# The experts' output bias: from a one-row matmul per output tile to a weighted add on VectorE

## The chip, the cores and the metric

The kernel runs on one core of a Trainium2 chip. The metric is the time of one execution on the device in microseconds; the number to be predicted is the median of several executions of the changed kernel. The trace is of one profiled execution of the kernel before, and its times count from the start of that execution's span.

## The reference

The program is one layer of a vision transformer on 64 images with 37 tokens each (36 patches and a class token) of width 192: patch embedding, attention with relative positions, and a mixture of eight experts. Only the last part matters here:

```python
logits = xf @ Wg                                   # T = 2368 tokens, 8 experts
topv, topi = jax.lax.top_k(logits, 2)
w = jax.nn.softmax(topv, axis=-1)
...                                                # each expert takes at most cap = 740 tokens, by priority
h = jax.nn.gelu(jnp.einsum('ecd,edh->ech', buf_e, W1) + b1[:, None, :], approximate=False)
out = jnp.einsum('ech,ehd->ecd', h, W2) + b2[:, None, :]
...
y_assign = out_flat[slot] * (w_ord * keep)[:, None]
y = jnp.zeros((T, C)).at[tok_rep].add(y_assign)
```

Each expert has 192 inputs, 768 hidden values and 192 outputs. b2, the output bias, is added to an expert's rows before they are weighted and added to the tokens' rows. The result is x + y, so what an expert adds to a token is w * (h W2 + b2).

## The kernel before, in words

The first 500 us hold the embedding, the attention, the ranking of the tokens, and a scatter of the tokens' rows into a buffer in DRAM with 740 rows for each expert. Then the eight experts follow one after the other, each of them spread over all engines. Buffers with two halves are indexed by p, the parity of the expert e.

Numbers are kept exact to about single precision by splitting each operand into a high and a low part of the type fp32r, and adding three products. The weights W2 stand in w2hl, whose two halves are the high and the low part (D = 192 columns each); the hidden values stand in hTh (high) and hTl (low), with the hidden index on the partitions in HC = 6 blocks. The 740 rows of an expert are NT = 6 tiles, five of 128 rows and one of 100.

What each engine does for expert e:

- SyncE (SP) issues the loads for the next expert in `load_next`: w1 (L532 to L535), w2 (L538), the rows (L547, L550), and the biases in `load_biases` (L542, L543). Before the loads of the biases it waits for s_hg and s_w2l. Instructions of SP run in their written order.
- TensorE runs `hidden` (L908, 60 matmuls, for each of the six blocks ten), then `expert_rows` for the next expert (L887, 12 transposes), then `results`: for each tile i a one-row matmul of the bias (L926), and for each of the six blocks c a matmul of the low hidden values with the high weights (L932, 192 columns) and one of the high hidden values with both halves of the weights (L934, 384 columns). Four PSUM banks serve the six tiles in turn, so the fifth tile waits (s_ye) until the first has been written out. `hidden` waits at its second block until all six tiles of the expert before are written out.
- ScalarE copies the high parts of the bias (L1086) and of w2 (L1087) once s_yp says that the last results are done, applies the Gelu (L1093, L1096), and copies the next rows (L1078) and the next w1 (L1073).
- VectorE runs `hidden_low` (low parts of the bias, L1482, of w2, L1483, and of the hidden values, L1488 and L1489), `rows_low` for the next expert (L1464, L1465), `results`, and `routing` for the next expert (weights wsel and destinations dsti). In `results` it waits for the gathered sums (s_acc), and then for each tile adds the weighted product of the high hidden values with the low weights to acc (L1501), and the rest of the product to that, which gives ye (L1508). Tiles 0 and 1, and 2 and 3, go in pairs; ahead of tile 2 stand the low parts of the next w1 (`w1_low`, L1458, L1459).
- GpSimd runs `expert`: it waits until all scatters of the expert before have landed (s_ys), gathers the six tiles of the tokens' running sums from `out` in DRAM into acc (L1642), and scatters each ye tile back to `out` as soon as it is written (L1648). These are indirect DMAs; GpSimd is busy while it issues each.

So the order of the work on each engine is written out by hand, and semaphores bind the engines to each other. The last action of the program is SP's wait for the last scatters.

Of the kernel before, what the change touches and what calls it, by code (L numbers as in the profile page):

```python
# [18 lines left out]
D = 192  # L19
# [71 lines left out]
def build(nc, x, ln1_g, ln1_b, W_lin, b_lin, ln2_g, ln2_b, pos_embedding, cls_token,  # L91
# [6 lines left out]
    with ExitStack() as ctx:  # L98
# [15 lines left out]
        eidx = sb("eidx", [128, E])  # L114
        one_row = sb("one_row", [1, 128])
        h_all = sb("h_all", [G, NG + 2, D])
        b1s = sb("b1s", [128, 2, HC])
        b2r = sb("b2r", [1, 2, D])
        first = sb("first", [128, 2, NT])
# [156 lines left out]
        w2hl = sb("w2hl", [128, HC, 2, D], F32R)  # L276
        b2hl = sb("b2hl", [1, 2, D], F32R)
        onesr = sb("onesr", [1, 128], F32R)

# [95 lines left out]
        s_ex = [sem(f"expert_rows_loaded{p}") for p in range(2)]  # L375
        s_eb = [sem(f"expert_biases_loaded{p}") for p in range(2)]
        s_w1r = sem("w1_loaded")
        s_w2r = sem("w2_loaded")
# [38 lines left out]
        def _(sp):  # L417
# [123 lines left out]
            def load_biases(e, p):  # L541
                sp.dma_start(b1s[:, p], b1[bass.ds(e, 1)].rearrange("a p c -> p (a c)")).then_inc(s_eb[p], 16)  # L542
                sp.dma_start(b2r[:, p], b2[bass.ds(e, 1)]).then_inc(s_eb[p], 16)  # L543

# [25 lines left out]
            def load_next(e, p, more):  # L570
# [7 lines left out]
                if more:  # L578
                    sp.wait_ge(s_di, e)
                    sp.wait_ge(s_xep, e)  # L580
                    load_rows(e + 1, 1 - p)
                    sp.wait_ge(s_hg, e * HC)
                    sp.wait_ge(s_w2l, e)
                    load_biases(e + 1, 1 - p)
# [13 lines left out]
        def _(pe):  # L598
# [314 lines left out]
            def results(e):  # L913
# [6 lines left out]
                for i in range(NT):  # L920
# [4 lines left out]
                    both = lambda w: w.rearrange("p a d -> p (a d)")  # L925
                    pe.matmul(PS[0:n, bank, 0:2 * D], onesr[:, 0:n], both(b2hl[:, :, :]), start=True, stop=False)  # L926
                    at = slice(128 * i, 128 * i + n)
                    for c in range(HC):
                        if i == 0 and c == HC - 1:
                            pe.wait_ge(s_hg, e * HC + HC)  # L930
                            pe.wait_ge(s_hl, e * HC + HC)
                        pe.matmul(PS[0:n, bank, 0:D], hTl[:, c, at], w2hl[:, c, 0, :], start=False, stop=False,  # L932
                                  skip_group_check=True)
                        last = pe.matmul(PS[0:n, bank, 0:2 * D], hTh[:, c, at], both(w2hl[:, c, :, :]),  # L934
                                         start=False, stop=(c == HC - 1))
                    last.then_inc(s_yp, 1)
# [17 lines left out]
        def _(act):  # L954
# [126 lines left out]
            def expert(e, p, i2, first):  # L1081
# [3 lines left out]
                act.wait_ge(s_eb[p], i2 * 32 + 32)  # L1085
                nc.scalar.copy(b2hl[:, 0, :], b2r[:, p, :])  # L1086
                nc.scalar.copy(w2hl[:, :, 0, :], w2r[:, :, :]).then_inc(s_w2h, 1)  # L1087
# [28 lines left out]
        def _(dve):  # L1116
# [10 lines left out]
            v.memset(onesb[:, :], 1.0)  # L1127
            v.memset(one_row[:, :], 1.0)
            v.memset(nhalf[:, :], -0.5).then_inc(s_setv, 1)
# [350 lines left out]
            def hidden_low(e, p):  # L1480
                dve.wait_ge(s_w2h, e + 1)
                v.tensor_tensor(b2hl[:, 1, :], b2r[:, p, :], b2hl[:, 0, :].bitcast(F32), ALU.subtract)  # L1482
                v.tensor_tensor(w2hl[:, :, 1, :], w2r[:, :, :], w2hl[:, :, 0, :].bitcast(F32), ALU.subtract  # L1483
# [8 lines left out]
            def results(e, p, i, more):  # L1492


                dve.wait_ge(s_acc, e * (16 * NT) + 16 * NT)
                for n in range(NT):
                    if more and n == 2:
# [13 lines left out]
            v.memset(w1l[0:64, 1, :].bitcast(F32), 0.0).then_inc(s_zw, 1)  # L1511
            v.tensor_copy(onesr[:, :], one_row[:, :])
            w1_low(0)
# [200 lines left out]
```

## Time and profile before

| | |
|---|---|
| three executions | 719.29, 717.29 and 719.85 us; median 719.29 |
| span of the profiled execution | 719.5 us; no other time is recorded for it |
| TensorE (PE) busy | 580.0 us, 81% |
| VectorE (DVE) busy | 447.2 us, 62% |
| ScalarE (ACT) busy | 270.7 us, 38% |
| GpSimd (POOL) busy | 250.6 us, 35% |

The span reaches from the first to the last instruction of the profiled execution. The experts fill it from about 501 us on. PE rows are matmuls and PEld rows the weight loads that belong to them. A value in square brackets at the end of a row is how long the engine had been idle before, and who ended the wait; "issue" stands where the profile shows no releaser.

### The profile page before, as it was taken

The numbers are of one execution on the slowest core, as the hardware profiler recorded it, in microseconds if no ns is written. First come the engines' busy times: TensorE is split into PE (matmuls) and PEld (weight loads), VectorE is DVE, ScalarE is ACT, GpSimd is POOL, SyncE is SP. The second block draws the span as 40 slices with busy tenths as digits, with TensorE's granted clock in tenths as the row PEclk, the third lists the DMA queues.
The fourth block names the chain that finished last, engine by engine and source line by source line (L and its number), as shares of the span: only waits on it lengthen the run. The fifth ranks groups of instructions, "written<-read, shape, count | busy, mean of one in ns | idle before, by whom it ended". The sixth has DMA issues, their size and how long they took to land.

```text
span 719.5 us, 13241 instructions
## 1 busy us (share of the span) xinstructions
PE 580.0 (81%) x4688; PEld 543.7 (76%) x4688; DVE 447.2 (62%) x996; ACT 270.7 (38%) x409; POOL 250.6 (35%) x237
## 2 busy tenths in 40 slices
PE   5978028999999999999975699201899999999993
PEld 5968018998998899889964699201788998999883
DVE  5828344777677767776775984200576676767661
ACT  1312034344244424442411990100635744663450
POOL 0248200101110110011002288684435655554553
PEclk9989559999999999999987555555799999999998
DMA  9799962210121012102205212124534454453110
GB/s 205 160 222 248 273 117 45 44 39 15 35 43 31 14 42 43 29 15 43 43 1 142 62 39 51 41 53 117 132 96 133 133 162 124 106 172 103 48 27 26
DMA packets 70372, 62.51 MB, mean 87 GB/s; under 512 B 33291, under 2 KB 59740, under 8 KB 69574
## 3 DMA queue, kind: packets, MB, share of 16 engines
q1 hardware_dynamic: 60102, 51.20, 29.7%
q0 software_dynamic: 10240, 10.93, 5.7%
q8 instruction: 17, 0.28, 0.2%
q14 instruction: 13, 0.11, 0.1%
HBM read 41.69 MB, written 22.42 MB: 89 GB/s over the span
## 4 chain that ended last, share of the span: by engine, by line
PE 54%; SPq 11%; issue 8%; POOL 7%; ACT 7%; DVE 7%; DMA 3%; DVEq 2%; POOLq 0%; ACTq 0%
PE PS L908 11%; PE PS L934 8%; POOL routed_rows L1625 6%; PE PS L713 5%; PE PS L690 5%; PE PS L932 5%; PE PS L669 4%; ACT wide L971 4%; PE PS L926 2%; SPq L464 2%; PE PS L704 2%; PE PS L706 2%; PE PS L705 2%; SPq L435 2%; PE PS L684 2%
## 5 line engine op out<-in xcount | busy, mean ns | idle before, releaser
L1536 POOL TENSOR_TENSOR rs<-ve,nhalf 111x1 f32<-111x1 f32 (+2 forms) x37 | 24.6, 665 | 279.8 <-DVE ve L1222 208.2
L934 PE MATMUL PS<-w2hl,hTh 128*128 128x384 f32 (+1 forms) x288 | 84.7, 356 | 0.0
L1625 POOL DMA_INDIRECT routed_rows<-xr_all,sloti x44 | 67.3, 1529 | 38.5 <-issue 38.5
L932 PE MATMUL PS<-w2hl,hTl 128*128 128x192 f32 (+1 forms) x288 | 77.2, 268 | 0.0
L1648 POOL DMA_INDIRECT out<-ye,dsti x48 | 49.6, 1034 | 64.8 <-DVE ye L1508 55.7
L1642 POOL DMA_INDIRECT acc<-out,dsti x48 | 58.1, 1211 | 40.1 <-issue 25.9
L908 PE MATMUL PS<-xeT,w1h 128*128 128x370 f32 x288 | 65.6, 336 | 3.5 <-issue 3.5
L932 PEld LDWEIGHTS PS<-w2hl,hTl 128*128 128x128 f32 (+1 forms) x288 | 53.6, 186 | 8.9 <-issue 8.9
L1489 DVE TENSOR_TENSOR hTl<-hf,hTh 128x740 fp32r<-128x740 f32 x48 | 44.6, 928 | 22.0 <-ACT hTh L1096 14.3
L908 PEld LDWEIGHTS PS<-xeT,w1h 128*128 128x128 f32 x288 | 51.7, 192 | 3.9 <-issue 3.9
L934 PEld LDWEIGHTS PS<-w2hl,hTh 128*128 128x128 f32 (+1 forms) x288 | 53.0, 184 | 0.4
L669 PE MATMUL PS<-xT,wh 128*128 128x222 f32 x264 | 46.7, 286 | 5.5 <-DVE xT L1236 5.5
L887 PE MATMUL PS<-ident,xe 128*128 128x128 f32 x96 | 12.7, 287 | 46.4 <-DMA xe<-routed_rows 46.4
L1093 ACT ACTIVATE hf<-PS,b1s 128x740 f32<-128x740 f32 x48 | 42.3, 881 | 18.8 <-PE PS L908 14.7
L908 PE MATMUL PS<-xeT,w1l 128*128 128x370 f32 x192 | 48.7, 335 | 0.0
L887 PEld LDWEIGHTS PS<-ident,xe 128*128 128x128 f32 x96 | 11.9, 152 | 46.7 <-DMA xe<-routed_rows 46.5
L669 PEld LDWEIGHTS PS<-xT,wh 128*128 128x128 f32 x264 | 37.8, 198 | 7.9 <-issue 7.8
L1501 DVE SCALAR_TENSOR_TENSOR acc<-PS,wsel,acc 128x192 f32<-128x192 f32 (+1 forms) x48 | 19.6, 416 | 34.8 <-PE PS L934 19.2
L628 PE MATMUL PS<-narrow 128*128 128x192 f32 x216 | 39.6, 336 | 0.0
L690 PE MATMUL PS<-wide 111*111 111x96 f32 x352 | 38.2, 269 | 0.0
L1464 DVE TENSOR_TENSOR xeT<-PS,xeT 128x740 fp32r<-128x740 f32 x8 | 7.4, 929 | 49.5 <-ACT xeT L1078 48.6
L1253 DVE SCALAR_TENSOR_TENSOR wide<-PS,ind,wide 111x296 f32<-111x296 f32 x66 | 34.6, 524 | 5.2 <-issue 1.9
(186 smaller groups left out, 1481.5 us busy)
## 6 DMA issues: line engine op xcount, KB each, us to landing
wide<-x SPq DMA_DIRECT2D x12, 576.0 KB, 14.0
w1r<-L_ffn_W SPq DMA_DIRECT2D x16, 384.0 KB
rel_scores<-wide SPq DMA_DIRECT2D x66, 73.0 KB
w2r<-L_ffn_W SPq DMA_DIRECT2D x8, 576.0 KB
routed_rows<-blank SPq DMA_DIRECT2D x1, 4508.0 KB, 25.8
xe<-routed_rows SPq DMA_DIRECT2D x8, 490.0 KB
w1r<-L_ffn_W SPq DMA_DIRECT2D x16, 192.0 KB
wide<-rel_scores SPq DMA_DIRECT2D x22, 111.0 KB, 2.3
```

The lines of the kernel that those rows point to most:

```text
L628: last = pe.matmul(PS[:, 4 + u % 4, 0:D], xTt[:, u % 2, c, :], W_cen[:, c, :], start=(c == 0), stop=(c == PC - 1))
L669: last = pe.matmul(PS[:, bank, (m % 2) * G2:(m % 2 + 1) * G2], lhsT, xT[:, b_, :], start=(nth == 0 and m % 2 == 0), stop=(nth == len(BLOCK ...
L690: last = pe.matmul(heads(4 - 2 * g, V)[:, j, :], pT[:, g, j * G:(j + 1) * G], v_sb[:, g, h * V:(h + 1) * V], start=(j % HB == 0), stop=Tru ...
L713: last = pe.matmul(PS[0:G, 2 * g + n, 0:HB * V], xT[:, b_, g * G:(g + 1) * G], (wh, wl)[w][:, b_, at:at + HB * V], start=(nth == 0), stop= ...
L908: last = pe.matmul(PS[:, hidden_bank(c) + n, 0:HALF], (w1h, w1l)[hl][:, b_, w], xeT[:, b_, n * HALF:(n + 1) * HALF], start=(nth == 0), sto ...
L932: pe.matmul(PS[0:n, bank, 0:D], hTl[:, c, at], w2hl[:, c, 0, :], start=False, stop=False, skip_group_check=True)
L934: last = pe.matmul(PS[0:n, bank, 0:2 * D], hTh[:, c, at], both(w2hl[:, c, :, :]), start=False, stop=(c == HC - 1))
L1093: last = nc.scalar.activation(hf[:, c % 2, :].rearrange("p (a n) -> p a n", a=2), src, ACT.Gelu, bias=b1s[:, p, c:c + 1])
L1489: v.tensor_tensor(hTl[:, c, :], hf[:, c % 2, :], hTh[:, c, :].bitcast(F32), ALU.subtract).then_inc(s_hl, 1)
L1625: p_.indirect_dma_start(xbuf, bass.IndirectOffsetOnAxis(ap=sloti[:, k, g:g + 1], axis=0), xr_all[:, g, :], None, bounds_check=E * CAP - 1, ...
L1642: p_.indirect_dma_start(acc[0:r, p, n, :], None, out, bass.IndirectOffsetOnAxis(ap=dsti[0:r, p, n:n + 1], axis=0), bounds_check=B * T - 1, ...
L1648: p_.indirect_dma_start(out, bass.IndirectOffsetOnAxis(ap=dsti[0:r, p, n:n + 1], axis=0), ye[0:r, p, n, :], None, bounds_check=B * T - 1, ...
```

## The change

The bias leaves TensorE. The one-row matmul of each tile goes, and with it the row of ones and the split of the bias into a high and a low part (two small instructions for each expert, one on ScalarE and one on VectorE). Instead the bias is loaded to all 128 partitions, and VectorE adds it, times the weight of each row, to the gathered sums in acc, six instructions for each expert, before the first result tile is taken up. A drain of VectorE follows them. SP's load of the next biases now waits for these adds (s_bu). In the result tiles the order of the two matmuls of a block is exchanged, so that the first one writes all 384 columns.

```diff
-        b2r = sb("b2r", [1, 2, D])
+        b2r = sb("b2r", [128, 2, D])
...
-                sp.dma_start(b2r[:, p], b2[bass.ds(e, 1)]).then_inc(s_eb[p], 16)
+                sp.dma_start(b2r[:, p], bc(b2[bass.ds(e, 1)], [128, D])).then_inc(s_eb[p], 16)
...
                     sp.wait_ge(s_hg, e * HC)
-                    sp.wait_ge(s_w2l, e)
+                    sp.wait_ge(s_bu, e)
                     load_biases(e + 1, 1 - p)
...
-                    pe.matmul(PS[0:n, bank, 0:2 * D], onesr[:, 0:n], both(b2hl[:, :, :]), start=True, stop=False)
                     at = slice(128 * i, 128 * i + n)
                     for c in range(HC):
                         if i == 0 and c == HC - 1:
                             pe.wait_ge(s_hg, e * HC + HC)
                             pe.wait_ge(s_hl, e * HC + HC)
-                        pe.matmul(PS[0:n, bank, 0:D], hTl[:, c, at], w2hl[:, c, 0, :], start=False, stop=False,
-                                  skip_group_check=True)
-                        last = pe.matmul(PS[0:n, bank, 0:2 * D], hTh[:, c, at], both(w2hl[:, c, :, :]),
-                                         start=False, stop=(c == HC - 1))
+                        pe.matmul(PS[0:n, bank, 0:2 * D], hTh[:, c, at], both(w2hl[:, c, :, :]),
+                                  start=(c == 0), stop=False, skip_group_check=True)
+                        last = pe.matmul(PS[0:n, bank, 0:D], hTl[:, c, at], w2hl[:, c, 0, :], start=False,
+                                         stop=(c == HC - 1), skip_group_check=True)
...
-                nc.scalar.copy(b2hl[:, 0, :], b2r[:, p, :])
...
-                v.tensor_tensor(b2hl[:, 1, :], b2r[:, p, :], b2hl[:, 0, :].bitcast(F32), ALU.subtract)
...
                 dve.wait_ge(s_acc, e * (16 * NT) + 16 * NT)
+                dve.wait_ge(s_eb[p], i * 32 + 32)
+                for n in range(NT):
+                    r = tile_rows(n)
+                    last = v.scalar_tensor_tensor(acc[0:r, p, n, :], b2r[0:r, p, :], wsel[0:r, p, n:n + 1],
+                                                  acc[0:r, p, n, :], ALU.mult, ALU.add)
+                last.then_inc(s_bu, 1)
+                dve.drain()
...
-            v.tensor_copy(onesr[:, :], one_row[:, :])
```

## Rows read from the trace of the kernel before

**Rows 1.** Busy time of each engine in the stretch of one expert.
```profile
core 0: us, PE busy (x) PEld busy (x) DVE busy (x) ACT busy (x) POOL busy (x), PEclk, DMA share, GB/s
559.30:584.20 24.90, 24.90 (x152) 22.64 (x151) 17.28 (x32) 13.09 (x15) 14.00 (x12) 1.00 0.42 115
```
**Rows 2.** The chain that ended last, one expert (start us, us, what).
```profile
559.36 10.11 PE PS L908 x60
569.47 1.27 PE PS L887 x12
...
584.23 10.11 PE PS L908 x60
```
**Rows 3.** Timeline of TensorE, one result tile of 128 rows.
```profile
577.51 0.44 PE L926 MATMUL PS<-b2hl,onesr 1*128 1x384 f32 x1
...
578.07 0.36 PE L934 MATMUL PS<-w2hl,hTh 128*128 128x384 f32 x1
...
579.50 0.36 PE L934 MATMUL PS<-w2hl,hTh 128*128 128x384 f32 x1
579.78 0.44 PE L926 MATMUL PS<-b2hl,onesr 1*128 1x384 f32 x1
```
**Rows 4.** Timeline of the weight loads at the start of that tile.
```profile
577.51 0.18 PEld L926 LDWEIGHTS PS<-b2hl,onesr 1*128 1x128 f32 x1 [0.18 <-issue]
577.88 0.19 PEld L932 LDWEIGHTS PS<-w2hl,hTl 128*128 128x128 f32 x1 [0.19 <-issue]
```
**Rows 5.** What L1501 waited for (us in total, times).
```profile
  DMA acc<-out,dsti: 5.8, 4
```
**Rows 6.** Timeline of GpSimd: experts 0, 2 and 3, and the last.
```profile
536.35 1.01 POOL L1648 DMA_INDIRECT out<-ye,dsti  x1 [0.92 <-issue]
...
586.08 1.01 POOL L1648 DMA_INDIRECT out<-ye,dsti  x1 [0.84 <-DVE ye L1508]
590.07 1.52 POOL L1642 DMA_INDIRECT acc<-out,dsti  x1 [2.98 <-issue]
...
598.18 1.08 POOL L1642 DMA_INDIRECT acc<-out,dsti  x1 [0.30 <-issue]
603.07 1.26 POOL L1648 DMA_INDIRECT out<-ye,dsti  x1 [3.80 <-DVE ye L1508]
...
606.46 0.98 POOL L1648 DMA_INDIRECT out<-ye,dsti  x1 [0.83 <-DVE ye L1508]
607.75 0.99 POOL L1648 DMA_INDIRECT out<-ye,dsti  x1 [0.30 <-issue]
...
685.54 1.01 POOL L1648 DMA_INDIRECT out<-ye,dsti  x1 [0.91 <-DVE ye L1508]
...
710.30 1.01 POOL L1648 DMA_INDIRECT out<-ye,dsti  x1 [0.91 <-DVE ye L1508]
```
**Rows 7.** Timeline of VectorE around the start of results, experts 0 to 3 and 7.
```profile
524.65 0.40 DVE L1501 SCALAR_TENSOR_TENSOR acc<-PS,wsel,acc 128x192 f32<-128x192 f32 x1
...
549.56 0.42 DVE L1501 SCALAR_TENSOR_TENSOR acc<-PS,wsel,acc 128x192 f32<-128x192 f32 x1
...
573.54 0.92 DVE L1465 TENSOR_TENSOR xeT<-PS,xeT 64x740 fp32r<-64x740 f32 x1
...
600.99 0.74 DVE L1501 SCALAR_TENSOR_TENSOR acc<-PS,wsel,acc 128x192 f32<-128x192 f32 x2 [1.66 <-DMA acc<-out,dsti]
601.80 0.74 DVE L1508 SCALAR_TENSOR_TENSOR ye<-PS,wsel,acc 128x192 f32<-128x192 f32 x2
...
698.57 0.42 DVE L1501 SCALAR_TENSOR_TENSOR acc<-PS,wsel,acc 128x192 f32<-128x192 f32 x1 [2.11 <-DMA acc<-out,dsti]
```
**Rows 8.** VectorE: two successive rows of the timeline, and a group by form.
```profile
561.49 0.34 DVE L1482 TENSOR_TENSOR b2hl<-b2r,b2hl 1x192 fp32r<-1x192 f32 x1
561.76 1.34 DVE L1483 TENSOR_TENSOR w2hl<-w2r,w2hl 128x1152 fp32r<-128x1152 f32 x1
...
L1352 DVE SCALAR_TENSOR_TENSOR tmp<-tmp,iota 111x176 f32<-111x176 f32 x2 | 0.7, 344 | 0.2
```
**Rows 9.** Timeline of SP: the load of w2 in experts 3 and 6.
```profile
588.52 0.39 SPq L538 DMA_DIRECT2D w2r<-L_ffn_W  x1
...
662.63 0.39 SPq L538 DMA_DIRECT2D w2r<-L_ffn_W  x1
```
**Rows 10.** Busy time and granted clock (PEclk) around TensorE's idle time after the attention.
```profile
364.00:368.10 4.10, 1.04 (x10) 0.85 (x8) 3.75 (x8) 1.52 (x3) 0.17 (x1) 1.00 0.00 0
368.10:370.00 1.90, 1.60 (x8) 1.34 (x8) 1.72 (x5) 0.23 (x2) 0.00 (x0) 0.58 0.00 0
372.00:374.00 2.00, 2.00 (x13) 2.00 (x12) 1.35 (x2) 0.00 (x0) 0.00 (x0) 0.50 0.00 0
374.00:378.00 4.00, 3.59 (x31) 3.38 (x30) 2.21 (x4) 0.37 (x1) 0.00 (x0) 0.85 0.00 0
```

More of the change, by code:

```diff
@@ L114, in build @@
         eidx = sb("eidx", [128, E])
-        one_row = sb("one_row", [1, 128])
         h_all = sb("h_all", [G, NG + 2, D])
         b1s = sb("b1s", [128, 2, HC])
-        b2r = sb("b2r", [1, 2, D])
+        b2r = sb("b2r", [128, 2, D])
         first = sb("first", [128, 2, NT])
@@ L276, in build @@
         w2hl = sb("w2hl", [128, HC, 2, D], F32R)
-        b2hl = sb("b2hl", [1, 2, D], F32R)
-        onesr = sb("onesr", [1, 128], F32R)
         xeT = sb("xeT", [128, 3, CAP], F32R)
@@ L376, in build @@
         s_eb = [sem(f"expert_biases_loaded{p}") for p in range(2)]
+        s_bu = sem("expert_output_bias_used")
         s_w1r = sem("w1_loaded")
@@ L1127, in _ @@
             v.memset(onesb[:, :], 1.0)
-            v.memset(one_row[:, :], 1.0)
             v.memset(nhalf[:, :], -0.5).then_inc(s_setv, 1)
```

## The prediction

> **What bounds the kernel now.** I read the page first, then the busy times of one expert's stretch, then the chain that ended last, then the engines one by one in that stretch. The change touches only the mixture of experts, which runs eight times at the end. In one expert's 24.9 us TensorE is busy all the time at full clock, VectorE 17.3 us, ScalarE 13.1, GpSimd 14.0 [rows 1]. The chain confirms it: from expert to expert it stays on TensorE, 10.11 us of hidden products and 1.27 us of transposes, and what is left of the 24.87 us from one start of L908 to the next, 13.49 us, is the result tiles [rows 2]. So at first sight a TensorE instruction taken out of the result tiles is time gained. I therefore ask what comes next when TensorE gets faster.
>
> There is a second ring. The running sums lie in DRAM: GpSimd gathers six tiles of them into acc for an expert only when all six scatters of the expert before have landed, VectorE may add only when all six gathers have landed, and GpSimd scatters only what VectorE has written. Nothing of that ring is TensorE's. In this trace VectorE waited for the gathers four times, 5.8 us in all [rows 5]: the ring is nearly as long as TensorE's round already. How long it is decides this forecast.
>
> **What is removed on TensorE.** Between two one-row matmuls lie 2.27 us; the six pairs (c = 0 to 5) take 1.43 us from the first to the last L934, five steps of 0.286, so 1.72 us with the sixth [rows 3]. The rest, 0.55 us, is the bias matmul: it and the matmul behind it each have their weight load start 0.18 to 0.19 us late instead of ahead [rows 4], and it itself streams 384 columns. In the new order 384- and 192-column matmuls still alternate, across the tile's edge too, so I take 1.72 us a tile. Six tiles (the sixth, of 100 rows, is as much shorter as now) save 6 x 0.55 = 3.3 us: TensorE's round becomes 24.87 - 3.3 = 21.6 us. Eight times that would be 26 us, 3.7% of the span. (Lower bound: the edge keeps one late weight load of 0.18 us; then 2.2 us a round.)
>
> **What is added on VectorE.** Six scalar_tensor_tensor of 128x192 from SBUF to SBUF and a drain, ahead of the first result tile and behind the wait for the gathers. The nearest rows: L1352, the same operation in SBUF with 176 columns, takes 344 ns; L1482, 192 columns in SBUF, takes 0.34 us, but the next instruction starts 0.27 us after it [rows 8]. So 5 x 0.28 + 0.36 + 0.07 for the drain = 1.83 us. Bounds: 1.7 us by the pitch alone, 2.2 us if nothing overlaps (6 x 0.36 + 0.07); I take 1.83, since back-to-back VectorE work does overlap in these rows. The Trainium skill ("VectorE: DVE Perf Modes", section on the TRN2 errata) gives an fp32 tensor_tensor (N + 151) cycles of 0.96 GHz: 357 ns here, near the duration of L1482, and speaks of small tiles paying it each time; six would be 2.14 us, and the end some 2.4 us later than in my sum. The trace's pitch is what I go by.
>
> Removed there: L1482 (0.27 us) and ScalarE's copy of the bias; both lie after the last ye of an expert, while the ring is in its scatters and gathers, which cover them. The same cover hides the copy of onesr. Cost or gain: nothing; without that cover 0.27 us a round.
>
> **The ring, term by term.**
> (a) From the end of an expert's last scatter issue (L1648) to the start of VectorE's first L1501 on gathered sums: for the last expert 685.54 + 1.01 = 686.55 to 698.57, 12.0 us; for expert 3 587.09 to 600.99, 13.9 us; for expert 1 at most 537.36 to 549.56, 12.2 us, where VectorE came late [rows 6, 7]. Over the seven rounds it is 14.0, 13.9, 12.5 and 12.0 us where VectorE waited, at most 12.2 in the other three: at most 12.7 us in the mean. I take 12.6. It consists of the landing of the last scatter (587.09 to 590.07), six gather issues to 599.26 and the landing of the last [rows 6].
> (b) The added work: 1.83 us.
> (c) From there to the end of the last scatter issue when VectorE doesn't wait for TensorE. In expert 3: first scatter 2.08 us after 600.99; the third waits for ye 2, which stands behind w1_low (L1458, L1459) on VectorE; the fourth starts at 607.75, 6.76 us after; two more steps of 0.99 + 0.30 and a last issue of 1.01: 10.35 us [rows 6, 7].
>
> Now the ring is 12.6 + 10.35 = 22.95 us, under TensorE's 24.87, and TensorE leads. With the change it is 12.6 + 1.83 + 10.35 = 24.8 us, and TensorE needs 21.6. **The ring takes over, at almost exactly the old round**: what TensorE is given, it waits out. It would wait at the fifth result tile, whose bank is free only when ye of the first tile is written, some 3 us a round.
>
> Is anything else late in the new round? Counted from the gathers' landing, ye 0 ends at 1.83 + 1.23 = 3.1 us (its scatter started 0.85 us after its end, 603.07 to 602.22), ye 2 by the same row of the third scatter at 1.83 + 4.7 = 6.5, and ye 3 and two tiles of L1501 and L1508, 0.82 us each, make the last ye 8.5 us [rows 6, 7]; TensorE's second hidden block waits for that, then 5/6 of 10.11 us, 1.27 us of transposes: its result tiles begin at 18.2 us. ScalarE's two copies and VectorE's rows_low (L1464, L1465) follow in 3.7 us (now 570.74 to 574.46, [rows 2, 7]), at 21.9 us; two result tiles are done then too. The gathers land at 24.8. So TensorE's side has 2.9 us to spare, and VectorE stands waiting for the gathers.
>
> **The moved wait on SP.** load_biases(e+1) waits for the added s_bu, the adds of expert e-1, in place of s_w2l. Behind it on SP stands the load of w1, which waits for w1_low of the same results call, later on VectorE than the adds: nothing behind it starts later. The bias has most of a round to arrive. The load grows from 0.8 KB to 98 KB in 128 pieces, eight times; it is issued after the gathers have landed, and 16 DMA engines are under half busy in this stretch [rows 1]. I cost it at nothing; if it pushed a scatter, it would be tenths of a microsecond.
>
> **The sum.** Expert 0: VectorE comes to its results at 524.65 [rows 7] as now, so its last scatter issue ends at 524.65 + 1.83 + 10.35 = 536.8 (now 537.36, [rows 6]). Six rounds of 24.8: 685.6. The last round has no w1_low: 12.6 + 1.83 + first scatter at 2.08, five steps of 1.3, last issue 1.0: 24.0 us, so 709.6, against 711.31 now [rows 6]. The tail behind it (to 719.5, 8.2 us) stays. That is -1.7 us on the profiled 719.5, or 717.8; the median of the runs, 719.29, lies 0.2 below that span: **717.6 us**. A measurement of this kernel can tell about 0.5%, 3.6 us, from no change.
>
> **The rivals.**
> *TensorE's saving arrives.* It asks for a ring under 22 us, so term (a) under 9.8 us; the shortest of seven is 12.0. Time then, 22.0 us a round with VectorE's own chain: 719.5 - 8 x 2.9 = 696. Chance 0.05.
> *The ring runs at its short rows.* Four of the seven rounds had (a) at 12.2 or less, and the adds may cost 1.7: 24.0 us a round, 0.8 less eight times: 711. For it: the two long rounds share their neighbourhood with weight and row loads, which may fall elsewhere. Chance 0.24.
> *The ring runs at its long rows: slower.* One mechanism: the scatters' and gathers' landing meets the loads of w1, w2 and the next rows, as it may have in experts 2 and 3, and (a) is 13.95 us each time, ring 26.1: 1.3 us more in seven rounds, 727. It decides from a ring of 25.5 us on. For it: VectorE now frees w2r's buffer (L1483) before the last scatter, not after it, so these loads start earlier against the scatters. Against: the load of w2 was issued 1.4 us after the last scatter in expert 3 and 1.0 us after it in expert 6 (588.52 and 662.63, [rows 6, 9]), and only expert 3 was long. Chance 0.15.
> *The clock falls.* After a stretch of 4.1 us in which TensorE worked 1.04, the granted clock went from 1.00 (2.4 GHz) to 0.50 (1.2 GHz), and was full again some 6 us later [rows 10]. If each wait of 3 us did that, 3 us of work are lost a round, as much as the spare 2.9 us; an 8 us low would cost 1.1 us a round in up to seven, 725. The Trainium skill ("TensorE: Matmul & The Clock Gate", "HAM oscillation") warns of just this, a wait in each round that puts every burst back to half rate; by it alone the low would come in every round, and the time be that of this rival. The one case in the rows came behind a longer lull than the wait forecast here, hence a chance of only 0.07 that it costs measurably.
>
> **How the numbers follow.** No change to speak of, 0.49: it is the sum with each term within its rows. Faster by over 0.5%: 0.05 + 0.24 = 0.29. Slower by over 0.5%: 0.15 + 0.07 = 0.22. The range 709 to 727 leaves out the first rival, the far half of the clock's, and something of either ring rival: about 2 in 10.
>
> **What the profile after would show.** Result tiles 1.72 us apart without a break in the first four; no weight load that starts late at a tile's edge; a gap of about 3 us on TensorE before the fifth tile; first L1501 behind six adds of 0.28 us pitch; VectorE waiting for the gathers in nearly every expert, not in four; rounds of 24 to 25.5 us. I am wrong if VectorE still waits for TensorE in the result tiles, if (a) differs from 12 to 14 us, or if the adds' pitch is 0.4 us.

## The result, and the profile after

The changed kernel takes 728.82 us (median of four executions, 728.15 to 734.18); the kernel before, timed beside it on the same chip, 718.81 us (717.29 to 719.85). The ratio is 1.016, 95% interval 1.0121 to 1.0198: slower by 1.6%. The profiled execution took 728.64 us, its span 726.8 us. In the runs below two slow executions, of over twice the time of the others (1552.31 us of `adds_and_matmul_w2low_late` and 1837.55 us of `by_tile_w2low_late`), are left out of the medians.

In what follows line numbers are those of the changed kernel. The adds are L1493; L1501, L1508, L1483, L1489, L934 and L932 of before are now L1502, L1509, L1477, L1483, L929 and L931; L1642 and L1648 kept their numbers. Mind that L1483 now means the low hidden values.

The page after: busy time, the granted clock in 40 slices, and the chain that ended last by engine.

```profile
PE 567.6 (78%) x4640; PEld 543.8 (75%) x4640; DVE 459.7 (63%) x1034; ACT 268.8 (37%) x401; POOL 251.2 (35%) x237
...
PEclk9989569999999999999975555555998989989897
...
PE 31%; DVE 14%; POOL 13%; issue 13%; DMA 10%; ACT 7%; SPq 6%; DVEq 3%; POOLq 1%; ACTq 0%
```

The 8s among the last eleven slices of the clock are new lows in the experts' part. TensorE is busy 12.4 us less than before, and in one expert's stretch of the same length as [rows 1] it now works 20.55 of 24.90 us:

```profile
559.30:584.20 24.90, 20.55 (x123) 19.95 (x122) 17.14 (x29) 10.83 (x13) 11.53 (x10) 0.90 0.36 98
```

So the matmuls did go, and the chain, which stayed on TensorE from expert to expert before [rows 2], has moved to VectorE, GpSimd and the transfers. The view of the waits says to whom (us in total, times, longest):

```profile
POOL acc L1642 <- DMA out<-ye,dsti: 23.4, 6, 5.7
DVE acc L1493 <- DMA acc<-out,dsti: 23.1, 6, 6.1
...
PE PS L929 <- DVE ye L1509: 20.9, 5, 6.0
DVE acc L1502 <- PE PS L931: 7.1, 6, 2.0
```

VectorE waits 23.1 us for the gathers where it waited 5.8 [rows 5]; TensorE waits 20.9 us for a bank that ye has to free; and GpSimd waits for the landing of its own scatters, up to 5.7 us at a time. The first of the four lines is the new thing: in before no such wait was over 3.0 us. In GpSimd's timeline it is the idle time ahead of the first gather (L1642) behind the last scatter (L1648):

```profile
559.36 2.04 POOL L1648 DMA_INDIRECT out<-ye,dsti  x1 [0.30 <-issue]
566.03 1.04 POOL L1642 DMA_INDIRECT acc<-out,dsti  x1 [4.63 <-DMA out<-ye,dsti]
...
587.81 1.01 POOL L1648 DMA_INDIRECT out<-ye,dsti  x1 [0.56 <-issue]
591.81 1.48 POOL L1642 DMA_INDIRECT acc<-out,dsti  x1 [2.99 <-issue]
...
613.01 2.09 POOL L1648 DMA_INDIRECT out<-ye,dsti  x1 [0.30 <-issue]
615.41 1.01 POOL L1648 DMA_INDIRECT out<-ye,dsti  x1 [0.30 <-issue]
622.09 1.04 POOL L1642 DMA_INDIRECT acc<-out,dsti  x1 [5.67 <-DMA out<-ye,dsti]
```

Two things are to be seen: a landing of 3 us in one round and of 4.6 and 5.7 us in two others, and in the long rounds one scatter issue of 2.0 us in place of 1.0. Beside them, SP's loads of w2 and VectorE's subtraction for its low half (L1477), in the same three rounds:

```profile
560.66 0.39 SPq L536 DMA_DIRECT2D w2r<-L_ffn_W  x1
...
590.22 0.39 SPq L536 DMA_DIRECT2D w2r<-L_ffn_W  x1
...
614.39 0.39 SPq L536 DMA_DIRECT2D w2r<-L_ffn_W  x1
```
```profile
559.16 1.35 DVE L1477 TENSOR_TENSOR w2hl<-w2r,w2hl 128x1152 fp32r<-128x1152 f32 x1
...
588.71 1.36 DVE L1477 TENSOR_TENSOR w2hl<-w2r,w2hl 128x1152 fp32r<-128x1152 f32 x1 [0.34 <-issue]
...
612.89 1.35 DVE L1477 TENSOR_TENSOR w2hl<-w2r,w2hl 128x1152 fp32r<-128x1152 f32 x1
```

Where L1477 runs beside a scatter issue (559.16 beside 559.36, 612.89 beside 613.01), that issue takes 2.0 us; at 588.71, when the last issue is nearly over (588.82), it does not. L1477 frees the buffer that SP's next load fills, so in the same rounds the load is issued before the last scatter issue has ended (560.66 before 561.40, 614.39 before 616.42), and the landing is long; at 590.22 it comes after, and the landing is short. All seven rounds sort themselves so: landing 5.24, 4.63, 5.67 and 3.40 us where the load came first, 2.99, 2.36 and 2.06 us where it came later or there was none. In before it was 2.02 to 2.98 us in all seven. In the long landing the DMA engines are nearly full (windows of the landing in one long and one short round; last columns clock, DMA share, GB/s):

```profile
561.40:566.00 4.60, 4.60 (x29) 4.60 (x29) 3.73 (x5) 3.40 (x5) 0.00 (x0) 1.00 0.89 251
588.80:591.80 3.00, 3.00 (x20) 3.00 (x19) 2.93 (x4) 2.19 (x3) 0.02 (x1) 1.00 0.27 50
```

The rest came as forecast in kind. The adds, and the first result behind them:

```profile
547.88 2.06 DVE L1493 SCALAR_TENSOR_TENSOR acc<-b2r,wsel,acc 128x192 f32<-128x192 f32 x6 [5.11 <-DMA acc<-out,dsti]
550.04 0.74 DVE L1502 SCALAR_TENSOR_TENSOR acc<-PS,wsel,acc 128x192 f32<-128x192 f32 x2
```

They take 2.16 us. TensorE's tiles are 1.71 us apart (start of the second, third and fourth tile), and it stands at the fifth:

```profile
569.91 0.36 PE L929 MATMUL PS<-w2hl,hTh 128*128 128x384 f32 x1
...
571.62 0.36 PE L929 MATMUL PS<-w2hl,hTh 128*128 128x384 f32 x1
...
573.33 0.36 PE L929 MATMUL PS<-w2hl,hTh 128*128 128x384 f32 x1
...
579.53 0.69 PE L929 MATMUL PS<-w2hl,hTh 128*128 128x384 f32 x1 [4.32 <-DVE ye L1509]
```

In that wait the granted clock falls to 0.50 (1.2 GHz) and stays there some 6 us:

```profile
574.00:578.00 4.00, 1.21 (x9) 0.97 (x8) 1.92 (x6) 0.00 (x0) 0.28 (x1) 1.00 0.08 22
580.00:582.00 2.00, 2.00 (x9) 2.00 (x9) 1.95 (x4) 0.00 (x0) 1.38 (x2) 0.50 0.19 45
586.00:590.00 4.00, 4.00 (x25) 4.00 (x25) 3.29 (x10) 3.34 (x4) 1.99 (x2) 1.00 0.60 206
```

The same low comes with the waits of 5.11, 6.05 and 3.78 us in three other rounds; with one of 1.70 us it does not.

From the first of an expert's adds to the next expert's, the rounds are 27.62, 28.20, 26.74, 28.63, 24.59, 26.28 and 24.60 us, 26.7 in the mean, where the forecast had 24.8.

### The profile page after: what moved, and what is told of

The parts are those of the page before. It is cut to its first block, busy times and chain, and to the rows that moved or that the text cites. A ratio compares the mean times of both kernels' runs of the same rounds, so it can differ in the third digit from the quotient of the medians.

```text
span 726.8 us, 13183 instructions
## 1 busy us (share of the span) xinstructions
PE 567.6 (78%) x4640; PEld 543.8 (75%) x4640; DVE 459.7 (63%) x1034; ACT 268.8 (37%) x401; POOL 251.2 (35%) x237
## 4 chain that ended last, share of the span: by engine, by line
PE 31%; DVE 14%; POOL 13%; issue 13%; DMA 10%; ACT 7%; SPq 6%; DVEq 3%; POOLq 1%; ACTq 0%
POOL routed_rows L1625 6%; PE PS L711 5%; PE PS L688 5%; PE PS L667 4%; ACT wide L968 4%; DMA out<-ye,dsti 4%; POOL acc L1642 3%; PE PS L906 3%; DVEq L1117 3%; POOL out L1648 2%; DMA acc<-out,dsti 2%; DMA wide<-x 2%; PE PS L702 2%; PE PS L704 2%; PE PS L703 2%
## 5 line engine op out<-in xcount | busy, mean ns | idle before, releaser
L929 PE MATMUL PS<-w2hl,hTh 128*128 128x384 f32 (+1 forms) x288 | 94.2, 390 | 22.4 <-DVE ye L1509 20.9
L929 PEld LDWEIGHTS PS<-w2hl,hTh 128*128 128x128 f32 (+1 forms) x288 | 58.4, 203 | 26.7 <-DVE ye L1509 22.1
L1648 POOL DMA_INDIRECT out<-ye,dsti x48 | 53.8, 1120 | 66.6 <-DVE ye L1509 57.4
L931 PE MATMUL PS<-w2hl,hTl 128*128 128x192 f32 (+1 forms) x288 | 76.7, 266 | 0.0
L1642 POOL DMA_INDIRECT acc<-out,dsti x48 | 54.8, 1142 | 49.3 <-issue 26.0
L931 PEld LDWEIGHTS PS<-w2hl,hTl 128*128 128x128 f32 (+1 forms) x288 | 59.3, 206 | 0.0
L1483 DVE TENSOR_TENSOR hTl<-hf,hTh 128x740 fp32r<-128x740 f32 x48 | 44.7, 930 | 22.2 <-ACT hTh L1092 21.0
L885 PE MATMUL PS<-ident,xe 128*128 128x128 f32 x96 | 12.7, 287 | 46.3 <-DMA xe<-routed_rows 46.3
L885 PEld LDWEIGHTS PS<-ident,xe 128*128 128x128 f32 x96 | 11.9, 152 | 46.6 <-DMA xe<-routed_rows 46.4
L1083 ACT CAST w2hl<-w2r 128x1152 fp32r<-128x1152 f32 x8 | 9.3, 1158 | 80.3 <-PE PS L931 66.7
```

The source lines that it names most:

```text
L931: last = pe.matmul(PS[0:n, bank, 0:D], hTl[:, c, at], w2hl[:, c, 0, :], start=False, stop=(c == HC - 1), skip_group_check=True)
L1483: v.tensor_tensor(hTl[:, c, :], hf[:, c % 2, :], hTh[:, c, :].bitcast(F32), ALU.subtract).then_inc(s_hl, 1)
L1642: p_.indirect_dma_start(acc[0:r, p, n, :], None, out, bass.IndirectOffsetOnAxis(ap=dsti[0:r, p, n:n + 1], axis=0), bounds_check=B * T - 1, ...
L1648: p_.indirect_dma_start(out, bass.IndirectOffsetOnAxis(ap=dsti[0:r, p, n:n + 1], axis=0), ye[0:r, p, n, :], None, bounds_check=B * T - 1, ...
```

## The experiments

The theory after the result has two parts, both from L1477 running ahead of GpSimd: the load that it lets go lengthens the landing of the scatters (1), and the subtraction itself lengthens one scatter issue (2). The rivals: the adds are slow by themselves; the clock's fall is what costs; the long landings come from the shorter pauses of the ring and not from the loads. "Landing" below is the time from the end of an expert's last scatter issue to the start of the next one's first gather, and a round is counted from the first VectorE instruction on the gathered sums, both from the timelines. The first gather of all begins anywhere from 503.8 to 511.4 us in these traces, and the spread is there already ahead of the ranking (VectorE's first instruction on the priorities begins between 387.8 and 395.2 us), so single spans are good to some 4 us; the ratios stand on several executions.

**The loads held back** (`loads_late`): SP issues the w2 and row loads only when all gathers of the expert have landed.

```diff
+                sp.wait_ge(s_acc, e * (16 * NT))
```


> The changed kernel with one wait more on SP: the loads of the next w2 and of the next rows start only when the six gathers of the expert before have landed, so they are off the last scatters. Theory (collision): VectorE, no longer held up by TensorE, frees w2r while the last scatters are still under way; the loads of w2 and rows then stretch the landing of these scatters from 2.0 to 3.0 us (before) to up to 5.7 us. With the loads moved that landing is 2.0 to 2.6 us in every round, the mean round falls from 26.7 to about 25.3 us, and the time to about 719 us. Rival (the adds and their bias load alone lengthen the round): landing and round stay, 727 to 730 us. Rival (clock): low clock after TensorE's waits sets the round, 726 us or more.

Measured: 723.87 us, ratio 1.0068 (1.003 to 1.0105). All seven landings are 2.06 to 2.96 us, so part 1 is shown: with the scatters as they were and only the loads later, the long landings are gone, and 5 us with them. Issues of 1.99, 2.09 and 1.79 us remain, since the subtraction (here L1478) still runs beside them, and two sets of gathers took 9.1 and 9.8 us; the time stays 5 us above the expectation.

Which of the two begins first decides whether an issue is lengthened. In the round below, the issue that begins 0.16 us before the subtraction keeps its 0.98 us; the next one begins inside it and ends 0.89 us after it:

```profile
583.78 0.98 POOL L1649 DMA_INDIRECT out<-ye,dsti  x1 [0.31 <-issue]
585.07 1.12 POOL L1649 DMA_INDIRECT out<-ye,dsti  x1 [0.30 <-issue]
...
583.94 1.36 DVE L1478 TENSOR_TENSOR w2hl<-w2r,w2hl 128x1152 fp32r<-128x1152 f32 x1 [0.33 <-issue]
```

In after, `loads_late` and `no_adds` together 16 scatter issues begin while the subtraction runs. Each ends 0.85 to 0.89 us after it, and so takes 1.11 to 2.09 us.

**The subtraction held back** (`w2low_late`): L1477 goes behind the second of the six low hidden blocks, some 3 us later.

```diff
-                dve.wait_ge(s_w2h, e + 1)
-                v.tensor_tensor(w2hl[:, :, 1, :], w2r[:, :, :], w2hl[:, :, 0, :].bitcast(F32), ALU.subtract
-                                ).then_inc(s_w2l, 1)
...
+                    if c == 2:
+                        dve.wait_ge(s_w2h, e + 1)
+                        v.tensor_tensor(w2hl[:, :, 1, :], w2r[:, :, :], w2hl[:, :, 0, :].bitcast(F32), ALU.subtract
+                                        ).then_inc(s_w2l, 1)
```


> The changed kernel with VectorE's low part of w2 moved behind the low part of the second hidden block, some 3 us later in each expert, which moves the release of w2r and the loads behind it as well. Theory (collision): no scatter issue of 2.0 us any more (they all take 1.0 to 1.25) and a landing of 2 to 3 us: round about 25 us, time 715 to 719 us. Rival (adds alone): 727 to 730 us. Rival (clock): 726 us or more.

Measured: 718.03 us, ratio 1.0001 (0.9972 to 1.003). GpSimd's timeline and the window of the landing:

```profile
555.72 1.02 POOL L1649 DMA_INDIRECT out<-ye,dsti  x1 [0.31 <-issue]
559.05 1.74 POOL L1643 DMA_INDIRECT acc<-out,dsti  x1 [2.32 <-DMA out<-ye,dsti]
```
```profile
556.70:559.05 2.35, 2.35 (x16) 2.35 (x15) 2.28 (x4) 1.54 (x3) 0.03 (x1) 1.00 0.02 1
```

No scatter issue is over 1.25 us, no landing over 2.98, and the DMA engines are nearly idle in the landing shown. The subtraction now lies beside the gathers and lengthens an issue there (1.74 us above). Both parts of the theory are shown: moving one instruction of 1.35 us takes back the whole loss. Of the 5.8 us between `loads_late` and this run, the scatters of the seven rounds have 3.4 by the two profiles; the rest is open (the first gather begins at 507.65 us there and at 503.84 here).

The rounds are 24.86 to 25.60 us, and TensorE waits for ye seven times, 14.9 us in all, 3.1 at most. The clock falls to 0.50 in three of these waits (2.47, 3.07 and 2.45 us), and stays at 1.00 in the other four (1.16 to 2.38 us):

```profile
548.00:550.00 2.00, 2.00 (x9) 2.00 (x9) 1.95 (x3) 0.00 (x0) 1.24 (x1) 0.50 0.24 49
599.00:601.00 2.00, 2.00 (x9) 2.00 (x9) 1.95 (x3) 0.00 (x0) 1.25 (x1) 0.50 0.16 49
650.00:652.00 2.00, 2.00 (x10) 1.96 (x9) 1.88 (x5) 0.00 (x0) 1.69 (x2) 0.50 0.21 69
```

It costs nothing here: from the first add to the end of the last scatter issue the seven rounds take 12.47 to 12.51 us, with the low and without it. It is the case that the prediction described.

**The same move in the kernel before** (`before_w2low_late`), to see whether it is worth anything by itself (the bias's low half, one line more, moves with it):

```diff
+                    if c == 2:
+                        dve.wait_ge(s_w2h, e + 1)
+                        v.tensor_tensor(b2hl[:, 1, :], b2r[:, p, :], b2hl[:, 0, :].bitcast(F32), ALU.subtract)
```

> The kernel before with nothing but the low parts of w2 and of the bias moved behind the second hidden block. Theory: in the kernel before the loads start after the last scatter, so there is no collision to mend: same, 716 to 720 us. Rival (the move is a gain by itself, whatever the ring does): 712 us or less.

Measured: 717.86 us, ratio 1.0002 (0.9983 to 1.0021). It is no gain by itself: before, the last scatter waits for its ye ([0.91 <-DVE ye L1508], [rows 6]), VectorE comes to the subtraction after it, and every load of w2 is issued 0.95 to 1.43 us after the last scatter issue. The move only shifts time within the round: with the subtraction beside the gathers their longest issue in a round takes 2.5 to 3.8 us, term (a) of the prediction is 13.9 us in the mean in place of 12.7, and the part from the first result to the last scatter issue 11.1 in place of 12.1.

**The adds left out** (`no_adds`; one small copy keeps the signal to SP), **and both** (`no_adds_w2low_late`):

```diff
-                for n in range(NT):
-                    r = tile_rows(n)
-                    last = v.scalar_tensor_tensor(acc[0:r, p, n, :], b2r[0:r, p, :], wsel[0:r, p, n:n + 1],
-                                                  acc[0:r, p, n, :], ALU.mult, ALU.add)
-                last.then_inc(s_bu, 1)
-                dve.drain()
+                v.tensor_copy(first[0:1, p, 0:1], b2r[0:1, p, 0:1]).then_inc(s_bu, 1)
```


> The changed kernel without the six adds and without their drain, so the output lacks the experts' output bias; the wide load of the bias stays and is taken up by one element's copy. Theory (adds lie on the ring of gathers and scatters, 2.16 us a round): round 24 to 24.6 us with the collisions left as they are, time about 712 us; if the ring were not the bound but TensorE, round 21.6 and 693 us. Rival (clock or TensorE's waits): less than half of that, 722 us or more.

> The changed kernel without the six adds (the output lacks the experts' output bias) and with the low part of w2 moved behind the second hidden block. Theory (two things lengthened the ring: the adds, and the collision of VectorE's w2 work and the loads behind it with the last scatters): without either the ring is 22.7 us a round, landing 2 to 3 us, 701 to 705 us; so the adds cost some 15 us where there is no collision (against 718.0 with them). Rival (the ring has another part that gives way, or TensorE's clock): 710 us or more.

Measured: 717.69 us (ratio 0.9986, 0.9951 to 1.0021) and 702.65 us (0.9806, 0.9768 to 0.9844). The first was expected near 712: without the adds the landing got long in six rounds, 4.6 to 5.4 us, so the collision ate what the adds gave back. The second came as expected, with rounds of 21.6 to 23.6 us: here TensorE's saving arrives.

**The matmul kept and the adds made as well** (`adds_and_matmul`: the kernel before with the adds, so that the bias counts twice), **and that with the subtraction held back** (`adds_and_matmul_w2low_late`):

```diff
-        b2r = sb("b2r", [1, 2, D])
+        b2r = sb("b2r", [128, 2, D])
...
-                    sp.wait_ge(s_w2l, e)
+                    sp.wait_ge(s_bu, e)
...
+                dve.wait_ge(s_eb[p], i * 32 + 32)
+                for n in range(NT):
+                    r = tile_rows(n)
+                    last = v.scalar_tensor_tensor(acc[0:r, p, n, :], b2r[0:r, p, :], wsel[0:r, p, n:n + 1],
+                                                  acc[0:r, p, n, :], ALU.mult, ALU.add)
+                last.then_inc(s_bu, 1)
+                dve.drain()
```


> The kernel before with the six adds, the drain and the wide load of the bias, but with the one-row matmuls kept, so the bias is added twice. Theory (ring with collision): TensorE's round of 24.87 us and the ring of 25.1 us lie side by side, VectorE is not earlier than in the kernel before, so the loads meet no scatter: 719 to 723 us. Rival (the adds or the wide load by themselves lengthen the landing): 727 us or more.

> The kernel before with the six adds beside the one-row matmuls (the bias is added twice), now with the low part of w2 late. That kernel took 734 us where 719 to 723 was expected. Theory (the collision is set off by any round in which GpSimd's scatters queue up, whether TensorE is fast or not): without the collision the ring of 24.9 us and TensorE's 24.87 lie side by side, 718 to 723 us. Rival (TensorE's clock, low after its waits, cost those 15 us): 728 us or more.

Measured: 734.05 us (1.0213, 1.0171 to 1.0254) and 724.46 us (five executions, 721.88 to 726.28; 1.0073, 1.0037 to 1.0109). The first misses its expectation by 11 us, the second is 1.5 us above its own. In the first, a scatter issue of 3.30 us lies beside the subtraction (558.23 to 559.57) and the low hidden values that follow it, and one of 3.15 us lies so three experts later:

```profile
558.45 3.30 POOL L1656 DMA_INDIRECT out<-ye,dsti  x1 [0.31 <-issue]
567.51 1.04 POOL L1650 DMA_INDIRECT acc<-out,dsti  x1 [5.76 <-DMA out<-ye,dsti]
```

and here the clock's fall does cost: at the half clock the longer tiles come too late for VectorE, which waits at the last one, and the last scatter issue ends 14.23 us after the first add in both rounds that have the low, where rounds with neither the low nor a long issue take 12.5 to 12.7. In the second run the clock stays at 1.00 through the experts.

```profile
583.00:586.00 3.00, 3.00 (x11) 2.30 (x11) 1.87 (x5) 0.00 (x0) 1.88 (x3) 0.50 0.85 255
```
```profile
588.38 0.42 DVE L1509 SCALAR_TENSOR_TENSOR acc<-PS,wsel,acc 100x192 f32<-100x192 f32 x1 [2.83 <-PE PS L935]
```

These eight together take the change apart (us):

| bias matmul | adds | subtraction where it was | subtraction held back |
|---|---|---|---|
| yes | no | 718.8 (before) | 717.9 |
| yes | yes | 734.1 | 724.5 |
| no | yes | 728.8 (after) | 718.0 |
| no | no | 717.7 | 702.7 |

In the right-hand column no landing is over 3.1 us, though issues of up to 1.7 us (scatters) and 3.8 us (gathers) remain. There the adds cost 6.6 us while TensorE has the matmul and 15.4 us without it (they take 8 x 2.16 = 17.3 us); the removal of the matmul gives 15.2 us without the adds, and 6.4 us with them. Adds and matmul cancel. The left-hand column minus the right-hand one is what the early place of the subtraction costs: 0.9, 9.6, 10.8 and 15.0 us. In the 9.6 the two rounds at the half clock have some 3. The cost is small only in before, where the loads come after the scatters.

**Shortening the ring by w1's low half** (`w2low_late_w1low_early`): on top of `w2low_late`, w1_low moves from the middle of the result tiles to ahead of the adds.

```diff
+                if more:
+                    w1_low(e + 1)
...
-                    if more and n == 2:
-                        w1_low(e + 1)
```


> The changed kernel with the low part of w2 late as before, and with the low part of the next w1 ahead of VectorE's wait for the gathers, where VectorE stands idle, in place of between the second and third result tile. Theory (ring): the third scatter no longer waits for it; GpSimd's six issues then follow one another, ring 1.0 to 1.2 us shorter, 23.7 us a round, 709 to 711 us. Rival (VectorE's work is not what the scatters wait for): 717 to 719 us.

Measured: 723.14 us, 1.0088 (1.006 to 1.0117), a miss by 12 us. Taking 1.9 us of VectorE's work out of the stretch from the first add to the last scatter issue shortened it only from 12.5 to 11.76 us: the first scatter starts 4.23 us after the first add either way, and then GpSimd needs 7.53 us for six issues, so most of w1_low had been hidden behind GpSimd. In four rounds an issue of 1.5 us took the gain back. And VectorE comes to its adds up to 0.9 us later, and the gathers take up to 9.8 us, so the part from the last scatter to the first add is 13.3 us in the mean against 12.7. In the rounds that makes 1.6 us more than in `w2low_late`. Expert 0 adds 2.2: nothing is waited for there that could hide w1_low, and its first add comes 17.57 us after the first gather against 15.42. What is left of the 5.1 us between the two medians is open.

**One add for each tile, with a semaphore for each gather** (`by_tile_w2low_late`): VectorE adds the bias to tile n, right ahead of that tile's result, when gather n has landed, and need not wait for all six.

```diff
-                dve.wait_ge(s_acc, e * (16 * NT) + 16 * NT)
...
+                    dve.wait_ge(s_acc[n], e * 16 + 16)
```


> The changed kernel with a semaphore for each of the six gathered tiles, so that VectorE adds the bias to a tile and takes up its result as soon as that tile has landed, in place of waiting for all six; and the low part of w2 late. Theory (ring): GpSimd's part of a round is then 2.3 us landing, 8.5 us gathers and 7.8 us scatters, under 19 us, and TensorE leads at 21.6 us a round without breaks: 692 to 697 us. Rival (TensorE's saving is not there, the round stays near 24.9): 717 us.

> The kernel before with a semaphore for each of the six gathered tiles and nothing else. Theory: TensorE leads there, so nothing changes but the two rounds in which VectorE waited: 716 to 719 us, same. Rival (the ring already held the kernel before): 712 us or less.

Measured: 707.70 us (three executions, 706.35 to 708.67), ratio 0.9863 (0.983 to 0.9896): faster than both kernels, but 11 us above the expectation. The same exchange of semaphores in the kernel before (`before_by_tile`, whose results then wait tile by tile) gives 718.59 us, 1.0007 (0.997 to 1.0045), as expected: six of its seven rounds stay at 24.86 us, TensorE's. The collision is back, now with the w1 load:

```profile
556.07 1.40 POOL L1648 DMA_INDIRECT out<-ye,dsti  x1 [0.30 <-issue]
565.55 1.21 POOL L1642 DMA_INDIRECT acc<-out,dsti  x1 [8.09 <-DMA out<-ye,dsti]
```
```profile
557.50:565.50 8.00, 8.00 (x54) 7.95 (x53) 6.38 (x8) 6.44 (x9) 0.00 (x0) 1.00 1.01 232
```

SP issued w1 from 554.77 to 557.02, just ahead of the end of the scatters (557.47), and w2 and the rows at 560.37 to 561.91; the landing took 8.08 us with all DMA engines busy. But this is the small part of what is missing: four of the seven rounds take 23.24 to 23.26 us with landings of 5.95 to 6.61 us, as much as the rounds of `by_tile_loads_split` below, where the landing is 2 to 3 us. Only two rounds of 24.81 us, 1.55 us more each, can be laid to the long landing.

**All loads behind the first gather** (`by_tile_loads_late`), and **only w2 and the rows** (`by_tile_loads_split`, with the bias load moved behind w1's, so that w1's goes out some 5.5 us earlier in the round):

```diff
+                sp.wait_ge(s_acc[0], e * 16)
```
```diff
+                if not is_step(e, 1):
+                    sp.wait_ge(s_bu, e)
+                    load_biases(e, p)
+                sp.wait_ge(s_acc[0], e * 16)
...
-                    sp.wait_ge(s_hg, e * HC)
-                    sp.wait_ge(s_bu, e)
-                    load_biases(e + 1, 1 - p)
```


> As the last version with a semaphore for each gathered tile, but SP starts the loads of the next w1, w2 and rows only when the first gather of the expert before has landed, so all of them keep clear of the scatters. Theory (collision): in that version the landing of the last scatters took 5.8 to 8.1 us because the loads of w1, w2 and rows were issued beside them; now 2 to 3.5 us, GpSimd's part of a round 19 to 20 us, TensorE leads at 21.7 us a round: 692 to 698 us. Rival (the landing is long because the scatters follow one another without a pause, not because of the loads): landing stays over 5 us, 705 to 709 us.

> The version with six gather semaphores, an add for each tile, and VectorE's low half of w2 late; beside that, SyncE issues the bias load right behind the w1 load, and w2 and the rows only when the first gather of the expert has landed. Theory (the landing of the scatters grows where loads of weights are issued before the last scatter's issue has ended): the w1 load is issued some 3 us before the last scatters end and has mostly landed by then, the w2 and rows loads come behind the first gather, so the landing is 2 to 3.5 us, GpSimd's part of a round about 19 us, TensorE leads with rounds of 21.7 to 22 us, and the time is 693 to 699 us. Rival (the landing is long because the scatters now follow one another close behind gathers, or because the w1 load alone is enough): landing 5 us or more in most rounds, and 705 us or more.

Measured: 717.77 us (1.0006, 0.999 to 1.0022) and 705.44 us (0.9834, 0.9777 to 0.9891). In both the landing is 2.0 to 3.0 us in every round, as the theory has it, and the rival of the second (landing 5 us or more) is out. But both miss their times. In the first the w1 load now comes too late for ScalarE's copy, which VectorE's w1_low needs in the middle of its results:

```profile
ACT w1h L1071 <- DMA w1r<-L_ffn_W: 19.1, 6, 5.6
```

In the second six rounds are 23.25 to 23.31 us and the last is 20.92, and the chain of one round shows why:

```profile
553.43 0.43 DVE ye L1510
553.91 8.73 PE PS L907 x50
...
563.43 0.54 ACT hTh L1093
...
565.67 0.93 DVE xeT L1460
...
568.82 0.42 DVE acc L1503
```
```profile
PE PS L907 <- DVE ye L1510: 7.9, 7, 1.2
```

There is no transfer in it. A third ring has become the longest: TensorE's second hidden block waits for the last ye of the expert before, VectorE starts its results behind rows_low, which waits for the transposes behind the hidden products, and the results with the adds now end 9.6 us after their start (544.21 to 553.85; the prediction's 21.9 us for TensorE's side had reckoned with 8.5). The adds stand in this ring too. `by_tile_loads_split` has the lowest time of the versions that compute the whole reference; it and `by_tile_w2low_late` can't be told apart by their intervals.

## Why the prediction was wrong

The forecast was 717.6 us, with 709 to 727 as the range; 728.82 lies 1.8 us above it, and on the slower side, which had 0.22.

**What held.** The main step held: the ring of sums takes over at the old round, and TensorE's saving is waited out at the fifth tile (2.1 us a round in the mean in `w2low_late`, some 3 forecast). A tile takes 1.71 us (1.72 forecast) and no weight load starts late at its edge. SP's moved wait delays nothing: w1's load is issued at 553.64, right behind w1_low (553.43). What the larger bias load costs by itself was not tried. With the collision removed the sum comes out nearly term by term: in `w2low_late` term (a) is 12.66 us in the mean of seven rounds (12.6 forecast), terms (b) and (c) together 12.5 (12.18), and the time 718.03 us (717.6). That the time agrees so closely is in part luck: from the first add to the end of the last scatter issue the profile has 187.8 us where the sum has 185.0, and its first add came at 519.26 us where the sum has 524.65.

**The step that failed** is the weighing of the rival in which the ring runs at its long rows. Its mechanism was named, with the reason for it (VectorE frees w2r's buffer before the last scatter), given 0.15 and 727 us, and set aside because in before the loads of w2 were issued after the last scatter [rows 6, 9]. Those rows belong to rounds in which VectorE waits for TensorE's last tiles, and so falls behind GpSimd. In the round forecast it does not, and the prediction's own numbers say when L1477 comes: last ye at 8.5 us from the gathers' landing, six small instructions of the routing (1.7 us, now 557.49 to 559.16), so 10.2 to 11.5 us, with the load behind it, while the last scatter issue was to end at 12.2. In expert 3 of after it comes at 612.89 - 602.82 = 10.07 us. The sum moved the ring but left the neighbours of its scatters where they were: it kept the landing in term (a), and the issues of 1.0 us in term (c), as they are beside a VectorE that is late. The runs showed landings of up to 5.67 us and issues of up to 2.09 us in their place.

**The sizes.** From the first add to the end of the last scatter issue after takes 718.68 - 520.26 = 198.4 us; the forecast had 709.6 - 524.65 = 185.0. Of the 13.5 us between them, term (a) has 6.5 (seven rounds of 13.5 us in the mean in place of 12.6), four issues of 2.0 us have 4.2, and the adds 2.6 (2.16 in place of 1.83 us, eight times); 0.2 are left. The experts began 4.4 us earlier than in the profiled execution of before, which hid a third of it; that is chance, not a gain. Against it, the forecast took the median 0.2 us below the span of the profiled execution, and the median of after lies 2.0 us above its span.

**Term (b)** was taken from the pitch of L1482 and L1483; the adds come 0.33 us apart, not 0.28. The Trainium skill ("VectorE: DVE Perf Modes", section on the TRN2 errata) gives a formula for tensor_tensor by which the six would take 2.14 us, an estimate. The measured 2.06 us, with the 0.10 to L1502, is near it, and not near the sum by the pitch that the forecast preferred.

**The clock's rival** happened, and was cheap. In four rounds the granted clock fell to 0.50 (1.2 GHz) in TensorE's wait. In the one shown, with a wait of 4.3 us, it made VectorE wait 1.96 us for the last tile, and the last scatter issue ended 12.74 us after the first add in place of 12.5. The spare time on TensorE's side covered the rest, as forecast. In three of the four rounds with the low, this one among them, L1477 came 11.9 to 12.6 us after the first add, and in the three rounds without it 9.95 to 10.07; so there the load of w2, where there was one, came behind the scatters (590.22 against 588.82), and the next landing was short. The Trainium skill ("TensorE: Matmul & The Clock Gate", "HAM oscillation") has a wait in each round put every burst back to half rate. The traces agree in part: waits of 3.78 to 6.05 us in after and of 2.45, 2.47 and 3.07 us in `w2low_late` went with the low, waits of 1.16 to 2.38 us did not, of three waits of 2.49 us in `loads_late` two did, and in `w2low_late` the low cost nothing. That the clock would hardly cost was right; that a wait like the one forecast would leave the clock alone, for which the prediction argued from one longer lull, was not.

## What to carry to other kernels

When a change moves the bound from one engine to another, work out the new order in time of everything near the new bound, not only its length: an engine that waited for the old bound will run ahead, and the transfers that it lets go move with it. An indirect scatter whose landing stands in a ring is as long as the load traffic beside it makes it; hold bulk loads until it has landed, but no longer than their readers allow. And work moved from a full engine to a half-busy one costs nearly its whole length if it lands in a loop that is as long (15.4 of 17.3 us here).

## What the runs showed of the hardware

- The landing of a set of six scatters of 128x192 took 2.0 to 3.1 us where no load of w1, w2 or rows was issued in the last microseconds before the end of the last scatter issue, and 3.4 to 8.1 us where one was (DMA share 0.02 and 0.27 against 0.89 and 1.01 in the windows above). It sorts every round of the 14 traces: with the load of w2 issued 0.73 to 2.12 us before that end, or that of w1 0.8 to 3.1 us before it, the landing was long; with all of them 0.95 us or more after it, or over 4 us before it, it was short. The Trainium skill ("DMA: Bandwidth & Descriptors", "Issuing engines are not separate DMA queues") says that transfers issued by different engines share the same 16 DMA engines and interleave; the traces agree, and add the price.
- GpSimd's issue of a scatter takes 0.98 to 1.02 us alone. Begun while VectorE's 1.35 us subtraction with two inputs in SBUF runs, it ended 0.85 to 0.89 us after that in 16 of 16 cases in three traces, and took 2.09 us at most; begun before the subtraction, it kept its time. In `adds_and_matmul` two such issues took 3.30 and 3.15 us. The first of an expert takes 1.25 us beside w1_low and 1.03 without it. The Trainium skill ("GPSIMD Engine Reference", "8. Key points") has GpSimd and VectorE share their SBUF interfaces and contend where VectorE reads two inputs from SBUF; the traces agree. Moving the subtraction away brought the scatter issues behind the first back to 1.0 us.
